# One fp32 product with 64 weight columns a step in place of two with 32 in a recurrence of 1,024 steps

### What is the reference?

```python
def _L1_ffn_ref(x, W, V, gamma, beta):
    ...                                   # Wx = x @ W.T, normalised over all tokens
    Vt = V.T
    def step(yt, wx_t):
        yt = jax.nn.sigmoid(wx_t + yt @ Vt)
        return (yt, yt)
    y0 = jnp.zeros((B, H), dtype=Wx.dtype)
    _, ys = jax.lax.scan(step, y0, jnp.swapaxes(Wx, 0, 1))
    return jnp.swapaxes(ys, 0, 1)

t = t + _L1_ffn_ref(_ln_t(t), L1_ffn_W, L1_ffn_V, L1_ffn_gamma, L1_ffn_beta)
```

### Which lines change?

The loop over the two halves of the weight columns goes. One product takes all 64 columns and writes the same 64 partitions; it counts the semaphore up. Nothing else is changed.

```diff
                         pe.wait_ge(s.y, ONE + it * NCH + n)
-                        for k in range(0, C, Q):
-                            mm = pe.matmul(ps[k:k + Q, n % 8, 0:B], f.vw[:, k:k + Q], t.yx[:, n, :], start=True, stop=True)
-                        mm.then_inc(s.pre, 1)
+                        pe.matmul(ps[0:C, n % 8, 0:B], f.vw[:, :], t.yx[:, n, :], start=True, stop=True).then_inc(s.pre, 1)
```

### What does the profiler show before the change?

The page is one execution under the profiler, slowest core; times in us unless marked ns, Lnnn a source line. Parts: engine busy times, 40 slices in busy tenths (PEclk is TensorE's granted clock), DMA queues, the critical chain, the costliest instruction groups (busy, mean ns, idle before and its releaser), DMA issues. The chain is left out here.

```text
span 4285.2 us, 106668 instructions
## 1 busy us (share of the span) xinstructions
PE 3439.2 (80%) x42622; PEld 1931.6 (45%) x42622; DVE 2433.5 (57%) x3696; ACT 1711.6 (40%) x3362; POOL 521.8 (12%) x475
## 2 busy tenths in 40 slices
PE   0489999999999999999984655599999986555554
PEld 0244454444544445444431345466666652222222
DVE  7256766666676666766535743388888854211211
ACT  0234444444444444444423300055555544333332
POOL 0001111111111111111112100022222210000000
PEclk9689999999999999999997656699999998555555
DMA  6544444445444444443405100000000000000000
GB/s 124 106 126 112 115 119 113 122 110 126 117 107 126 106 122 116 119 124 99 109 15 117 43 4 5 9 11 10 15 10 10 15 6 0 0 20 20 0 20 20
DMA packets 119704, 285.61 MB, mean 67 GB/s; under 512 B 42795, under 2 KB 51123, under 8 KB 115219
## 3 DMA queue, kind: packets, MB, share of 16 engines
q1 hardware_dynamic: 115923, 269.07, 25.1%
q0 software_dynamic: 3392, 10.89, 1.1%
HBM read 49.02 MB, written 25.37 MB: 17 GB/s over the span
## 5 line engine op out<-in xcount | busy, mean ns | idle before, releaser
L481 PE MATMUL ps<-conv_hi,cw_glu_hi 128*128 128x512 f16 x2048 | 778.1, 380 | 2.2 <-DVE conv_lo L717 2.2
L482 PE MATMUL ps<-conv_lo,cw_glu_hi 128*128 128x512 f16 x2048 | 776.2, 379 | 0.0
L483 PE MATMUL ps<-conv_hi,cw_glu_lo 128*128 128x512 f16 x2048 | 776.2, 379 | 0.0
L1926 PE MATMUL ps<-rn_yx,fw_vw 128*32 128x32 f32 x4096 | 329.6, 252 | 317.6 <-ACT rn_yx L1937 315.4
L1926 PEld LDWEIGHTS ps<-rn_yx,fw_vw 128*32 128x32 f32 x4096 | 192.3, 140 | 455.0 <-ACT rn_yx L1937 452.6
L1937 ACT ACTIVATE rn_yx<-ps 64x32 f32<-64x32 f32 x1024 | 195.6, 191 | 426.3 <-PE ps L1926 426.1
L474 PE MATMUL ps<-conv_zz,cw_toep 64*32 64x64 f32 x16384 | 294.4, 223 | 57.8 <-DMA conv_zz<-conv_zw 43.4
L474 PEld LDWEIGHTS ps<-conv_zz,cw_toep 64*32 64x32 f32 x16384 | 253.9, 110 | 182.9 <-issue 182.9
L713 DVE STREAM_TRANSPOSE conv_y<-conv_zw 128x512 f32<-128x512 f32 x256 | 159.4, 680 | 294.1 <-ACT conv_zw L573 293.4
L481 PEld LDWEIGHTS ps<-conv_hi,cw_glu_hi 128*128 128x128 f16 x2048 | 200.0, 98 | 264.2 <-issue 48.1
L482 PEld LDWEIGHTS ps<-conv_lo,cw_glu_hi 128*128 128x128 f16 x2048 | 200.5, 98 | 261.8 <-issue 64.5
(11 more groups left out here) (336 smaller groups left out, 5592.6 us busy)
## 6 DMA issues: line engine op xcount, KB each, us to landing
conv_zz<-conv_zw SPq DMA_DIRECT2D x768, 132.0 KB, 2.4
conv_z<-conv_zs SPq DMA_DIRECT2D x64, 1024.0 KB, 5.0
conv_zz<-conv_zw SPq DMA_DIRECT2D x256, 131.9 KB, 2.4
conv_xio<-in_x_dram SPq DMA_DIRECT2D x64, 256.0 KB, 4.0
prep_xall<-in_x_dram SPq DMA_DIRECT2D x8, 1024.0 KB, 28.8
conv_tokens<-conv_xio POOLq DMA_DIRECT2D x32, 256.0 KB, 2.9
aw_x<-conv_tokens SPq DMA_DIRECT2D x8, 1024.0 KB, 22.3
attn_residual<-tn_res SPq DMA_DIRECT2D x32, 256.0 KB, 3.1
```

The costliest lines, as they stand in the source:

```text
L481: pe.matmul(o, w.glu_hi[:, k, col], cell(t.hi, par, k, j), start=(k == 0), stop=False)
L482: pe.matmul(o, w.glu_hi[:, k, col], cell(t.lo, par, k, j), start=False, stop=False)
L483: return pe.matmul(o, w.glu_lo[:, k, col], cell(t.hi, par, k, j), start=False, stop=(k == CH - 1))
L1926: mm = pe.matmul(ps[k:k + Q, n % 8, 0:B], f.vw[:, k:k + Q], t.yx[:, n, :], start=True, stop=True)
```

### How long did it take before?

| what | value |
|---|---|
| median of three runs | 4286.66 us |
| the profiled execution's own time | 4286.8 us |
| its span | 4285.2 us |
| mean granted TensorE clock, as a share of full speed | 0.862 |
| TensorE matmuls, share of the span | 80% |
| the product's matmul records (L1926) | 4,096, mean 252 ns, 329.6 us in sum |
| idle time of TensorE ahead of them | 317.6 us, of it 315.4 us until the sigmoid (L1937) |
| the sigmoid's records (L1937) | 1,024, mean 191 ns, 195.6 us in sum |

### What happened to the run time?

Change in run time: +2.0%.

| | before | with the change |
|---|---|---|
| median time | 4287.96 us (4 runs, 4282.85 to 4289.32) | 4374.27 us (4 runs, 4373.67 to 4377.1) |
| ratio | 1 | 1.0205 (95% interval 1.0187 to 1.0223) |
| the profiled execution's own time, its span | 4286.8 us, 4285.2 us | 4373.67 us, 4372.0 us |
| mean granted TensorE clock | 0.862 | 0.854 |
| records of the product, busy time | 4,096, 329.6 us | 2,048, 429.9 us |

The change made the kernel 86 us slower. The first start of the recurrence's matmuls is 3624.6 us before and 3624.0 us after, and the last is 4269.3 us and 4356.1 us, so the whole difference lies in the recurrence: 732.1 - 644.7 = 87.4 us over 1,023 steps, 85 ns a step.

What follows compares the result with a forecast made beforehand. The prediction took the recurrence's closed chain of product and sigmoid as the bound. Longer weight loads, net 0.095 us a step, gave 1,024 x 0.095 us = 97 us, and 4287 + 97 = 4384 us, range 4335 to 4402 us.

Steps and rivals of the forecast that it cites:

- the price of the weight columns: In each recurrence step, 32 more columns per weight load cost 0.11 us, read from norm-stage products at the same clock.
- half of the added load hide behind the first pass: In each recurrence step, a smaller loss if half the added weight load is hidden: 0.053 us a step, 4341 us.
- The bound: In the recurrence, a closed chain of product and sigmoid, 0.61 us a step, 1,024 times; nothing beside it ends later.
- saves next to nothing: In each recurrence step, removing one product's two records gains almost no time, as four records together fill only 0.32 us.
- its two prices, 0.10 and 0.11 us: Added time per recurrence step: 0.11 us from norm-stage weight columns, 0.10 us from the check estimate; 0.095 us was taken.
- company: In each recurrence step, follow-up rival: the two side-by-side products partly wait for each other, 20 ns a step or more.
- The other way out: In the recurrence, column groups really follow each other, so one product frees about 0.05 us a step: 4235 us; faster 0.07.
- The check by moving columns: Norm-stage estimate for a recurrence product: 0.47 us less about 0.05 us for 32 fewer moving columns, 0.42 against 0.32 us.
- The clock: TensorE's clock in the recurrence is already at its low level, 0.50 or 1.2 GHz, so it can hardly add time.

### Why was the prediction right in its main term and off in a smaller one?

**The main cause: the price of the weight columns.** The prediction read the price of a weight column from two products of the norm stage at the same low clock, 128 columns against 64, as 0.22 us for 64 columns, so 0.11 us a step for the 32 that the change adds. It was so, and it is why the changed kernel is slower: each product's weights are loaded inside the chain, and the loads got longer. Kernels with one product a step of 32, 48 and 64 weight columns took 4264.1, 4321.1 and 4374.3 us. The busy time of their weight loads was 184.3, 238.3 and 293.1 us, and the sigmoid's time (its own records and its wait for the product, summed over the steps) 601.6, 655.4 and 709.2 us: 107.6 us for 32 columns, 3.3 ns a step for each, evenly. Nor did half of the added load hide behind the first pass (the trace has two passes, each a load and a matmul record, for one fp32 product), the case for which the prediction had 4341 us.

**The bound.** That the chain of product and sigmoid sets the end, so that nothing hides the longer product, was right: the sigmoid's time grew by 87.5 us, the recurrence by 87.4 us and the median by 86.3 us.

**The missed step: what the second product had cost.** The prediction said that taking it away "saves next to nothing", because the four records fill only 0.32 us, and it allowed for some nanoseconds of it by taking 0.095 us in place of its two prices, 0.10 and 0.11 us. With the second product of 32 columns left out and nothing else changed, the sigmoid's time fell by 20.1 us, from 621.7 to 601.6, and the kernel took 4264.1 us against 4287.6; the rest of that difference lies ahead of the recurrence, whose first matmul started 3 us earlier in the profile. Between one and two products of 64 columns it was 20.1 us again. So the sum is 107.6 - 20.1 = 87.5 us, where the prediction had 97 us, and 4374 us where it had 4384. Only 8 of the 20 us show in the busy time of the matmul records (321.6 against 329.6 us); the other 12 are idle time of TensorE outside them, most of it between the end of the last record and the start of the sigmoid, about 47 ns a step against 37. The ends of those records are modelled, and an end that is modelled can't be read to a few nanoseconds. Where the company's 20 ns go is open; the kernel with both products in one column group (both write output partitions 0 to 31) also has four records a step, and its idle time of TensorE until the sigmoid was 301.8 us, as short as with one product (303.2 us). The mere number of records doesn't explain it.

The Trainium skill, "TensorE: Matmul & The Clock Gate", section "Measured speedup vs the span model", gives about 4 ns for each further tile beside the first. The measurement here has 20 ns for a second product, at 32 and at 64 weight columns, and it decides.

**The other way out.** The prediction's way to a faster kernel, 4235 us, was that the two column groups follow each other in truth. They don't: with both products sent to one column group the kernel took 4371.3 us, 84 us more than with two groups. The 0.05 us a step that one product was to free in that case had no row behind it; leaving the second product out freed 20 ns.

**The check by moving columns.** The prediction took 0.05 us for 32 moving columns. At 64 weight columns, 16 moving columns fewer took 26.9 us off the sigmoid's time, 27 ns a step, so the price was right in size.

**The clock.** It was expected to stay at its low level, and the recurrence ran at a granted clock of 0.50 before and after.

One sum agrees with all eight kernels. It was written down after the runs, so it is a fit and no forecast, and that a stretch hides behind another is worked out mainly from totals. Take w weight columns and m moving columns, in cycles of 1.2 GHz. First comes the first load, 2w. Then the second load (2w) and the first pass (2m) run beside each other, and the longer of the two counts. Last comes the last pass, 2m. A further product in the same column group adds the longer of 2w and 2m twice. One in another group adds 20 ns. The constant is set by the first line and the 20 ns by the runs with one product and two, and the last column is the sigmoid's time as measured.

| in a step | cycles | the sum gives, us | measured, us |
|---|---|---|---|
| one product, w 32, m 32 | 64 + 64 + 64 | set | 601.6 |
| one, w 48, m 32 | 96 + 96 + 64 | 655.4 | 655.4 |
| one, w 64, m 32 (the change) | 128 + 128 + 64 | 709.2 | 709.2 |
| one, w 64, m 16 | 128 + 128 + 32 | 682.3 | 682.3 |
| two in one group, w 32 | 4 x 64 + 64 | 709.2 | 709.2 |
| two side by side, w 32 (before) | 64 + 64 + 64, and 20 ns | 621.8 | 621.7 |
| two side by side, w 64 | 128 + 128 + 64, and 20 ns | 729.4 | 729.3 |
| two side by side, w 16 | 32 + 64 + 64, and 20 ns | 594.9 | 594.7 |

The Trainium skill, "TensorE: Matmul & The Clock Gate", section "LDWEIGHTS (loading the stationary operand)", says that a load's time goes with its weight columns, at one nanosecond for 1.2 columns. The trend agrees: 32, 48 and 64 columns lie on a line. By that rule the two loads of an fp32 product would take 53 ns more for 32 more columns, an estimate from that section. The runs here show 107 ns a step at the granted clock of 0.50, twice as much, and the measurement decides.

### What carries over to other kernels?

In a chain where each product waits for the result of the one before, its weights stand in the path each time, so count the weight columns of one product and not the products: splitting 64 columns into two groups of 32 was worth 107.6 us of loading and cost 20.1 us of company over the 1,024 steps. Below 32 weight columns, with 32 moving columns, a column less was worth only half as much. Read the price of a column from other products of the same type at the same granted clock, and don't take overlapping records as proof that the second is free: run it with one left out.

### What did the runs show that was not expected?

- A second fp32 product side by side in another column group cost 20.1 us at 32 weight columns and 20.1 us at 64, 20 ns a step, though the trace shows both starting within a few nanoseconds.
- With two products of 32 columns in one column group the sigmoid's time was 709.2 us, and with one product of 64 columns 709.2 us: a product more cost nothing of its own, only its weight columns.
- At 16 weight columns and 32 moving ones a weight column cost 1.7 ns (27.0 us for 16), above 32 it cost 3.3 ns.
